# Output-stage convolution and sums on TensorE, the halved cell one place later, and wide bf16 products behind the last LSTM step

**Profiler page.** One profiled execution on the slowest core, in us unless ns is written; L12 is line 12 of the kernel. 1 busy time (PEld: TensorE's weight loads), 2 busy tenths in 40 slices (PEclk: granted clock), 3 DMA queues, 4 the chain that ended last, 5 costly groups with the idle time before them and its releaser, 6 DMA issues. The chain is left out here.

```text
span 737.9 us, 16735 instructions
## 1 busy us (share of the span) xinstructions
PE 617.7 (84%) x5942; PEld 459.5 (62%) x5942; DVE 582.8 (79%) x1487; ACT 458.7 (62%) x1249; POOL 414.9 (56%) x418
## 2 busy tenths in 40 slices
PE   7999678687886887868788878999999999999864
PEld 4333256476654765646667868778777777777653
DVE  3432989999999999999899998556667667676774
ACT  2434888988989899899969884343334333334220
POOL 0641599997999979999998896001021111201122
PEclk9999899979999899998898999999999999999995
DMA  9102134312343122422223330000000000000000
GB/s 369 64 0 79 43 100 148 97 50 72 112 136 97 49 73 92 145 85 73 71 89 85 101 100 15 2 4 2 3 3 6 7 2 6 2 6 6 3 5 7
DMA packets 21426, 44.43 MB, mean 60 GB/s; under 512 B 2400, under 2 KB 3552, under 8 KB 20960
## 3 DMA queue, kind: packets, MB, share of 16 engines
q1 hardware_dynamic: 21344, 43.37, 18.3%
HBM read 42.31 MB, written 1.05 MB: 59 GB/s over the span
## 5 line engine op out<-in xcount | busy, mean ns | idle before, releaser
L1252 PE MATMUL PS<-cf,hC 128*128 128x128 f32 x1024 | 142.3, 284 | 29.3 <-DVE hC L1436 13.8
L1252 PEld LDWEIGHTS PS<-cf,hC 128*128 128x128 f32 x1024 | 121.7, 148 | 52.6 <-POOL hC L1409 21.7
L1409 POOL TENSOR_TENSOR hC<-p,Crow 128x1024 f32<-128x1024 f32 x43 | 101.4, 2360 | 16.2 <-DVE p L1449 16.0
L1167 PE MATMUL PS<-hp,Wh 128*128 128x48 f16 x2540 | 98.6, 184 | 11.1 <-DVE hp L1945 8.1
L1379 POOL TENSOR_TENSOR mid<-dtu,Brow 128x1024 f32<-128x1024 f32 x43 | 102.6, 2387 | 7.4 <-DVE dtu L603 5.6
L1167 PEld LDWEIGHTS PS<-hp,Wh 128*128 128x128 bf16 x2540 | 81.0, 96 | 41.0 <-DVE hp L1945 32.0
L1449 DVE TENSOR_TENSOR_SCAN p<-PS,mid 128x1024 f32<-128x1024 f32 x44 | 100.1, 2282 | 3.4 <-POOL mid L1379 1.4
L1449 DVE TENSOR_TENSOR_SCAN p<-mid,PS 128x1024 f32<-128x1024 f32 x42 | 95.3, 2276 | 3.3 <-ACT mid L1331 1.7
L1905 ACT ACTIVATE gate_factors<-PS 128x24 f32<-128x24 f32 x128 | 25.9, 202 | 111.2 <-PE PS L1167 103.5
L1857 PE MATMUL PS<-cb 128*128 128x256 bf16 x485 | 94.2, 272 | 0.0
L1331 ACT ACTIVATE PS<-dt,Aneg 128x512 f32<-128x512 f32 x130 | 84.3, 682 | 8.8 <-DVE p L1449 4.2
(11 more groups left out here) (344 smaller groups left out, 1347.1 us busy)
## 6 DMA issues: line engine op xcount, KB each, us to landing
Crow<-rows_bc SPq DMA_DIRECT2D x66, 256.0 KB, 3.3
Brow<-rows_bc SPq DMA_DIRECT2D x65, 256.0 KB, 3.5
p<-pack SPq DMA_DIRECT2D x1, 4133.0 KB, 16.4
cb<-conb SPq DMA_DIRECT2D x1, 1184.0 KB, 18.7
p<-pack SPq DMA_DIRECT2D x1, 1024.0 KB, 7.1
p<-pack SPq DMA_DIRECT2D x1, 528.5 KB, 3.9
rows_bc<-dtr SPq DMA_DIRECT2D x4, 128.0 KB, 3.1
y<-res SPq DMA_DIRECT2D x8, 64.0 KB, 1.6
```

The lines of the kernel that those rows point to most:

```text
L1167: return eng.matmul(into(g, WIDE), Wh3[:, i, g * 128:(g + 1) * 128], hp[:, (t - 1) % 2, part, :], start=False, stop=True, skip_group_check ...
L1252: mm = eng.matmul(PS[:, YB[q], at:at + 128], hC[g % RING][:, h, (2 * q + b) * 128:(2 * q + b + 1) * 128], ident, start=(n == 0 and at == 0 ...
L1409: eng.tensor_tensor(hC[g % RING], hst[g % RING], Crow[:, j % CROWS, :].unsqueeze(1).to_broadcast([128, 2, HALF]), ALU.mult)\
```

**Starting point.**

| | before |
|---|---|
| median of the runs, us | 736.05 |
| profiled execution: time, us | 739.68 |
| profiled execution: span, us | 737.9 |
| mean granted TensorE clock (share of full) | 0.953 |
| 500 to 600 us: PE, DVE, ACT, POOL busy, us of 100 | 95.26, 68.36, 37.96, 14.42 |
| 720 to 738 us: PE, DVE busy, us of 18; granted clock | 7.46, 8.53; 0.50 |
| chain that ended last: share of PE, DVE, ACT | 23%, 7%, 4% |

**Task.**

```python
x = x + attn0(cond0(x))                      # MoE, two-way Mamba
x = x + ternary(tanh_rnn(x))                 # RNN over 128 steps
# third layer: LSTM, then decayed attention
a = xw_t + prev_h @ Wh
next_c = sigmoid(a_f) * prev_c + sigmoid(a_i) * tanh(a_g)
next_h = sigmoid(a_o) * tanh(next_c)         # 128 steps in a chain
kv = (h @ Wk.T) * (h @ Wv.T)
state = cumsum(kv / scale) * scale
x = x + rmsnorm(sigmoid(h @ Wr.T) * state) @ Wo.T
# fourth layer: v = wavelet-gated x, then a routed mixture
routed = sum_e cw[e] * mlp_e(v)              # top 2 of 8; 4 are MLPs
routed += cw[4] * v + cw[6] * v + cw[7] * relu(v)
shared = causal_conv4(v, conv_w) + conv_b    # depthwise, 4 taps
x = x + routed + shared
```

**Change tried.** The depthwise convolution, the residual x3, the two weighted passes of v and the bias, which VectorE summed in eight operations per piece, become products accumulated in one PSUM bank (four diagonal taps, three identity products, beside the two of the MLPs), and ScalarE writes the sum out with the bias. GpSimd builds the four diagonal matrices. A piece now has 35 slots. The router's first product moves one slot ahead. The number of unread products in a step follows the number of tail products there. VectorE's halved cell comes behind the low half of the state. For the last piece the small operations of GpSimd go to VectorE. Behind the last step each of 35 slots begins with three unread 512-column bf16 products.

```diff
@@ preload_candidate_bias
-            eng.wait_ge(l_t, t)
+            eng.wait_ge(l_c, t + 1)
@@
-        TAIL, AFTER = 32, 32
+        TAIL, AFTER = 35, 35
@@ tail_pe
-            elif k == 18:
+            elif k == 17:
                 eng.wait_ge(t_vv, p + 1)
                 eng.matmul(AB4[:, 136:136 + E], vp[:, V], w("fWr"), ...)
-            elif k in (29, 30):
-                q = k - 29
+            elif k in (28, 29):
+                if k == 28:
+                    eng.wait_ge(t_m2, p + 1)
+                    eng.wait_ge(t_diag, DC)
+                    eng.wait_ge(v_pad, 1)
+                for q in (2 * k - 56, 2 * k - 55):
+                    eng.matmul(AB7[:, 0:PW], diagF[:, q, :], vp[:, p * PW + q * B:(p + 1) * PW + q * B],
+                               start=(q == 0), stop=False, skip_group_check=True)
+            elif k in (30, 31):
+                q = k - 30
                 eng.wait_ge(t_m3, p + 1)
...
                 if q:
-                    mm.then_inc(t_acc, 1)
+                    eng.matmul(AB7[:, 0:PW], ident, x3[:, S], start=False, stop=False, skip_group_check=True)
+            elif k == 34:
+                eng.wait_ge(t_pass46, p + 1)
+                eng.matmul(AB7[:, 0:PW], ident, m46[i][:, :], start=False, stop=False, skip_group_check=True)
+                eng.wait_ge(t_pass, p + 1)
+                eng.matmul(AB7[:, 0:PW], ident, m7[i][:, :], start=False, stop=True, skip_group_check=True)\
+                   .then_inc(t_acc, 1)
@@ tail_act
+            elif k == 34:
+                eng.wait_ge(t_acc, p + 1)
+                eng.activation(res[:, p * PW:(p + 1) * PW], AB7[:, 0:PW], ACT.Identity, bias=w("fcb")).then_inc(t_res, 1)
@@ tail_dve: k 17, 18, 27, 30, 31 (taps, x3, the two passes, the last sum) go
-                conv(1, eng.tensor_scalar(cva[i][:, :], src, by, w("fcb"), ALU.mult, ALU.add))
...
-                eng.tensor_tensor(res[:, p * PW:(p + 1) * PW], cva[i][:, :], AB7[:, 0:PW], ALU.add).then_inc(t_res, 1)
+            if p == PIECES - 1:
+                small(eng, p, k)
@@ small(): what tail_pool did
+        def tail_pool(eng, p, k):
+            if p < PIECES - 1:
+                small(eng, p, k)
@@
-        def tail_product(t):
-            return any(t - PT * (p + 1) in (0, 1, 3, 7, 14, 19, 20, 21, 22, 29, 30) for p in range(PIECES))
+        PRODUCTS = {0: 1, 1: 1, 3: 1, 7: 1, 14: 1, 19: 1, 20: 1, 21: 1, 22: 1, 28: 2, 29: 2, 30: 1, 31: 2, 34: 2}
+        def tail_products(t):
+            return sum(PRODUCTS.get(t - PT * (p + 1), 0) for p in range(PIECES))
@@ tensor
-                        keep_clock(eng, c, 2 if tail_product(t) else 3)
+                        keep_clock(eng, c, (3, 2, 1, 0)[min(tail_products(t), 3)])
                 for t in range(T, T + AFTER):
+                    for i in range(3):
+                        eng.matmul(PS[:, LB[0], 0:512], w("identb"), pick32[:, 0:512], start=False, stop=True,
+                                   skip_group_check=True)
                     tail_at(tail_pe, eng, t)
@@ vector
-                        eng.wait_ge(l_r, t + 1)
-                        eng.tensor_scalar(half_c[:, :], cell(t).rearrange("p (b k) -> p b k", k=3)[:, :, 2], 0.5, None,
-                                          ALU.mult).then_inc(l_c, 1)
                         eng.wait_ge(l_hi, t + 1)
                         eng.wait_ge(l_h, t + 1)
                         eng.tensor_tensor(hp[:, t % 2, 1, 0:B], Hs[:, t * B:(t + 1) * B], hp[:, t % 2, 0, 0:B],
                                           ALU.subtract).then_inc(l_lo, 1)
+                        eng.wait_ge(l_r, t + 1)
+                        eng.tensor_scalar(half_c[:, :], cell(t).rearrange("p (b k) -> p b k", k=3)[:, :, 2], 0.5, None,
+                                          ALU.mult).then_inc(l_c, 1)
@@ gpsimd
+                for q in range(DC):
+                    a0 = PACK1["fcw"][0] + q
+                    eng.tensor_scalar(diagF[:, q, :], ident, p1[:, a0:a0 + 1], None, ALU.mult).then_inc(t_diag, 1)
```

More of the change, by code:

```diff
@@ L1478, in pair @@
             return [sb(f"{name}{i}", shape, dt) for i in range(2)]
-        rr, kk, kv, kvs, cum, st, yy, sq2, rb, at, cva, cvb, m46, m7 = (
+        rr, kk, kv, kvs, cum, st, yy, sq2, rb, at, m46, m7 = (
             pair("tail_" + n, [128, PW]) for n in (
-                "r", "k", "kv", "kvs", "cum", "state", "y", "sq", "rstd", "attn", "conv", "tap", "pass", "relu"))
+                "r", "k", "kv", "kvs", "cum", "state", "y", "sq", "rstd", "attn", "pass", "relu"))
         var, lf, rs, nt, nu = (pair("tail_" + n, [128, 1]) for n in ("var", "lf", "rs", "nt", "nu"))
@@ L1497, in build @@
         t_dn, t_rp, t_pass46, v_pad = sem("tail_den"), sem("tail_route_pool"), sem("tail_pass46"), sem("v_pad")
+        diagF = sb("diag_taps", [128, DC, 128])
+        t_diag = sem("tail_diag")
         stored = sem("stored")
@@ L1661, in tail_pe @@
                 mm.then_inc(t_pick, 1)
-            elif k in (29, 30):
-                q = k - 29
+            elif k in (28, 29):
[8 more added lines that the diff above has]
+                q = k - 30
                 eng.wait_ge(t_m3, p + 1)
-                mm = eng.matmul(AB7[:, 0:PW], w("Wd")[:, q * 128:(q + 1) * 128], m3_[i][:, q * PW:(q + 1) * PW],
-                                start=(q == 0), stop=(q == 1), skip_group_check=True)
+                eng.matmul(AB7[:, 0:PW], w("Wd")[:, q * 128:(q + 1) * 128], m3_[i][:, q * PW:(q + 1) * PW],
+                           start=False, stop=False, skip_group_check=True)
                 if q:
-                    mm.then_inc(t_acc, 1)
+                    eng.matmul(AB7[:, 0:PW], ident, x3[:, S], start=False, stop=False, skip_group_check=True)
[5 more added lines that the diff above has]
+                   .then_inc(t_acc, 1)
         def tail_act(eng, p, k):
@@ L1688, in tail_act @@
                 eng.activation(rb[i][:, :], AB5[:, 3 * PW:4 * PW], ACT.Copy).then_inc(t_rb, 1)
-            elif k == 19:
+            elif k == 18:
                 eng.wait_ge(t_lg, p + 1)
@@ L1701, in tail_dve @@
             ts = slice(p * PT, (p + 1) * PT)
-            a0 = PACK1["fcw"][0]
             V = slice(PAD + p * PW, PAD + (p + 1) * PW)
@@ L1711, in route @@
                 eng.wait_ge(t_rt, 5 * p + n)
[L1713 to L1718, removed]
             if k == 2:
@@ L1723, in tail_dve @@
                 eng.tensor_tensor(kv[i][:, :], kk[i][:, :], AB5[:, 2 * PW:3 * PW], ALU.mult).then_inc(t_v, 1)
-            elif k == 3:
                 eng.wait_ge(t_v, p + 1)
@@ L1761, in tail_dve @@
                                   g1[:, :].unsqueeze(1).to_broadcast([128, PT, B]), ALU.mult).then_inc(t_vv, 1)
[L1762 to L1766, removed]
-                conv(1, eng.tensor_scalar(cva[i][:, :], src, by, w("fcb"), ALU.mult, ALU.add))
[L1768 to L1783, removed]
+            elif k == 19:
                 eng.wait_ge(t_rp, ROUTE * p + 2)
@@ L1787, in tail_dve @@
                 route(3, eng.tensor_copy(idf2[i][:, :], idx8[i][:, 0:2]))
-            elif k == 22:
+            elif k == 23:
                 eng.wait_ge(t_rp, ROUTE * p + 6)
@@ L1792, in tail_dve @@
                 eng.reciprocal(den2[i][:, :], den2[i][:, :]).then_inc(t_dn, 1)
-            elif k == 25:
+            elif k == 24:
                 eng.wait_ge(t_tg, p + 1)
@@ L1805, in tail_dve, with small @@
                 eng.tensor_tensor(m46[i][:, :], vp[:, V], AB6[:, 2 * PW:3 * PW], ALU.mult).then_inc(t_pass46, 1)
+            elif k == 30:
                 eng.scalar_tensor_tensor(m7[i][:, :], vp[:, V], 0.0, AB6[:, 3 * PW:], ALU.max, ALU.mult)\
                    .then_inc(t_pass, 1)
-            elif k == 31:
-                eng.wait_ge(t_sum, 2 * p + 2)
-                eng.wait_ge(t_acc, p + 1)
-                eng.tensor_tensor(res[:, p * PW:(p + 1) * PW], cva[i][:, :], AB7[:, 0:PW], ALU.add).then_inc(t_res, 1)
-        def tail_pool(eng, p, k):
+            if p == PIECES - 1:
+                small(eng, p, k)
+        def small(eng, p, k):
             i = p % 2
@@ L1834, in tail_pool @@
                 route(2, eng.tensor_tensor(sel2[i][:, :], s2[i][:, :], bias2[:, :], ALU.add))
-            elif k == 21:
+            elif k == 20:
                 eng.wait_ge(t_rt, 5 * p + 3)
```

**After the run.** New time over old: 1.0125, so slower.

The changed kernel takes 747.71 us (median of 4 runs, 745.85 to 747.98) against 737.37 us for the kernel before on the same chip (4 runs, 735.9 to 738.99): a ratio of 1.0125, 95% interval 1.01 to 1.015, so 9 to 10 us slower (10.3 us between the medians, 9.2 us by the ratio).

The account below looks back on a forecast made before the run. The prediction took the chain of 128 LSTM steps and then the last piece behind it to bound the end: 736.05 - 3 (steps) + 7 (behind the last step) = 740 us, range 733.5 to 745.5 us.

Parts of the forecast that it names:

- The steps end about 3 us sooner: In the 128 LSTM steps: 5 to 6 us gained by the halved cell, some 2.5 us lost to added float products.
- The halved cell, 5 to 6 us gained: In the LSTM steps: moved, it lets the state's low half start about 0.07 us sooner, in half to two thirds of steps.
- The added float products, 2.5 us lost in the steps: In the LSTM steps: seven more float products per piece, partly offset by fewer unread ones, about 0.4 us for each of seven pieces.
- Costs about 7 us: Behind the last LSTM step: TensorE's program order lengthens the stretch to the end of the span from 26 to 33 us.
- about 30 us: Behind the last step, TensorE's program order alone: 22.4 us of wide products plus some 7.5 us of float products.
- Its prices: TensorE behind the last step: about 0.21 us per 512-column wide product, about 0.22 us per two-record float product.
- The full clock and VectorE's shorter small operations help, but it would now stand behind the wide products: Behind the last step: both help the data's chain, which would now wait behind the wide products; no separate size given.

**Why the prediction was wrong.**

The prediction had the direction and the main cause, and missed the size: 740 us forecast, with a range of 733.5 to 745.5 us, and 747.71 us measured. The main cause of the outcome: behind the last LSTM step 105 unread 512-column products stand in TensorE's program order ahead of the real ones. Without them alone the changed kernel took 739.99 us, and the stretch from the last state to the end 27.8 us instead of 35.3 us; before the change it was 26.0 us. Of the 7.7 us missed, 3.0 us are a gain in the steps that did not come, 2.3 us a cost behind them that was put too low, and 1.3 us the base: the kernel before took 737.37 us beside the changed one, and 736.05 us in the runs that the forecast started from. The last 1.1 us lie within the spread of the changed kernel's runs, 2.1 us.

- **"The steps end about 3 us sooner": this step failed, in its mechanism.** The 128 steps took 251.47 us after 251.48 us. The forecast rested on two terms.
  - *The halved cell, 5 to 6 us gained.* The prediction saw VectorE issue the halved cell between the high and the low half of the state and took it for what held the low half up. The low half starts 0.35 us after the high half in both kernels, because it needs the full state, whose operation ends 0.25 us after the high half's start. The halved cell filled a gap. With it put back alone in its old place, the kernel took 747.62 us. An operation ahead of another in program order delays it only if the other could have started before the first is through.
  - *The added float products, 2.5 us lost in the steps.* The steps with the four convolution taps and the residual kept their times within 0.06 us. The step with the last two sums got longer, but fell back to 1.90 us with these sums still in it once only ScalarE's order was changed. So no such loss was found.
  - What did move was not in the prediction. The step that had held VectorE's part of the router's choice fell from 2.37 to 1.90 us when the choice moved out of it. The step in which ScalarE writes a sum out rose from 1.90 to 2.42 us, because the newer piece's key copy, VectorE's two products on it and the next cell stood behind that write-out. With the newer piece served first on ScalarE, this step took 1.90 us, the 128 steps 249.49 us, and the kernel 745.31 us. The two had cancelled, 2.66 us won against 2.74 us lost.
- **"Costs about 7 us" behind the last step: right in mechanism, undersized.** It was 9.3 us. The prediction summed TensorE's stream to "about 30 us" and the stretch to 33 us. Its prices held: a wide product took 0.217 us, 22.8 us for all, and a float product 0.22 us (36 of them ran there, 34 were counted). The sum left out the ten bf16 products of the two pieces (about 1 us) and had 3 us for all waits, write-out and store. Of these the store alone ends 2.0 us after the write-out, the write-out ends 0.4 us after the last sum, and 0.85 us pass from the last state to the first real product. The stream's last sum ended 32.9 us after the last state.
- **"The full clock and VectorE's shorter small operations help, but it would now stand behind the wide products": right.** With one wide product a slot instead of three, TensorE's granted clock is 1.00 in this stretch as with three, against 0.69 with none, and the stretch takes 26.35 us against 27.8 us with none. So one product a slot buys the whole clock and gains about 1.5 us net of its own cost, by one trace each, and the other two cost about 9 us.
- **The longer frame was not priced by itself.** By the frame are meant the 35 slots in place of 32 and the seven float products added to each piece. Without wide products the change still takes 1.8 us more behind the last step. `tail_gated` of the last piece, the operation that the MLPs' last products wait for, ends 0.5 us earlier than before, but from there to the end of the write-out it takes 4.0 us instead of 1.7: seven more float products now stand around that point, four of them 2.08 us of taps at a granted clock of 0.50 ahead of the MLPs' products. The wide products make it worse: 6.5 us, as the new frame ends two slots later behind the MLPs' last product than the old one. The same three products a slot, added to the kernel before, cost 3.1 us where they cost 7.5 us in the new frame, and most of the difference is the new frame's float products and slots, which a full TensorE queue can no longer hide.

The trace has 0.65 us for three wide products, 0.217 us each. The row agrees with the Trainium skill, "TensorE: Matmul & The Clock Gate", section "Wait — 56ns, not 53.3ns?", which gives 215.7 ns from start to start for 512 columns at the full clock.

**What to carry to other kernels.**

Work that is put in only to keep a clock up is cheap as long as it fits into the engine's waits. Where the engine's queue is in program order, sum it up as a stream: if filler plus real products come out longer than the stretch, the filler is the new bound; here a third of it held the clock as well. Before crediting a reordering, check when the operation behind was ready: compare its start with the end of what it reads, not with the operation in front of it. A write-out that waits for another engine belongs behind the work of the newer pieces in its slot, for all that follows in that queue waits with it.

**What the runs showed of the hardware.**

With one 512-column product a slot TensorE's granted clock stayed at 1.00 through the last stretch (18.88 us busy in 26.3 us, the real products included). With no such products it was 0.69 over that stretch (17.34 us busy in 27.7 us), and in the kernel before 0.59 (10.96 us busy in 25.9 us). In a step, the low half of the state, which reads the state's full value, started 0.10 us after that value's operation had ended (707.04 to 707.14). With an independent VectorE operation of 0.16 us put ahead of it, it started no later: 0.35 us after the high half with and without it.
